# Norm factors as a power on GpSimd, and bias products on row tiles, in a two-layer kernel's projections

### What is the reference?

```python
q = _silu(hs @ Wq + bq).reshape(Bn, Ln, H, DK).transpose(0, 2, 1, 3)
k = _silu(hs @ Wk + bk).reshape(Bn, Ln, H, DK).transpose(0, 2, 1, 3)
v = _silu(hs @ Wv + bv).reshape(Bn, Ln, H, DV).transpose(0, 2, 1, 3)
...
q = q * jax.lax.rsqrt(jnp.sum(q * q, axis=-1, keepdims=True) + 1e-06)
k = k * jax.lax.rsqrt(jnp.sum(k * k, axis=-1, keepdims=True) + 1e-06)
...
g = (hs @ Wg + bg).reshape(Bn, Ln, H, DV)
...
o = o * onorm_w * _silu(g)
```

### Which lines change?

The root on ScalarE and the reciprocal on VectorE are gone. GpSimd adds 1e-6 to the sums and raises them to the power of -0.5, as a tensor of exponents, before it multiplies with the root of beta; ScalarE waits for the sums of the tile before at the squares instead. `bias3`, whose three rows lay on partitions 0 to 2, is stored four times, at partitions 0, 32, 64 and 96, with zeros between. TensorE makes four weight products and then four bias products, each of 32 rows on its own row tile, into four banks; before, each bias product had 128 rows and followed its weight product. A bank is thus released to ScalarE when the four of its set are through.

```diff
@@ SyncE, end of the first stage
-            sp.dma_start(bias3[0:3, :], bias_s).then_inc(bias_in, 16)
+            for r in range(4):
+                sp.dma_start(bias3[32 * r:32 * r + 3, :], bias_s).then_inc(bias_in, 16)
@@ GpSimd
             for i in range(T + 1):
+                if i == 1:
+                    pool.wait_ge(v_prj, 1)
                 if i >= 1:
-                    pool.wait_ge(v_prj, i + 1)
+                    pool.wait_ge(p_red, 3 * i - 1)
+                    pool.tensor_scalar(prj_f[:, i - 1, 0:2 * H0], prj_n[:, (i - 1) % 2, :], 1e-6, None, ALU.add).then_inc(p_std, 1)
+                    pool.wait_ge(p_std, 2 * i - 1)
+                    pool.tensor_tensor(prj_f[:, i - 1, 0:2 * H0], prj_f[:, i - 1, 0:2 * H0], prj_pow[:, :], ALU.pow).then_inc(p_std, 1)
+                    pool.wait_ge(p_std, 2 * i)
                     pool.tensor_tensor(prj_f[:, i - 1, H0:2 * H0], prj_f[:, i - 1, H0:2 * H0], sb_tok[:, i - 1, :], ALU.mult).then_inc(p_sq, 1)
@@ TensorE
-            pe.wait_ge(bias_in, 16)
+            pe.wait_ge(bias_in, 64)
             for i in range(T):
-                for n in range(8):
-                    if i:
-                        pe.wait_ge(p_silu, 8 * (i - 1) + n + 1)
-                    pe.matmul(bank[n], xnT[:, P * i:P * i + P], wproj[:, 512 * n:512 * n + 512], start=True, stop=False)
-                    pe.matmul(bank[n], ones3[:, :], bias3[:, 512 * n:512 * n + 512], start=False, stop=True).then_inc(p_mm, 1)
+                for four in (range(4), range(4, 8)):
+                    for n in four:
+                        if i:
+                            pe.wait_ge(p_silu, 8 * (i - 1) + n + 1)
+                        pe.matmul(bank[n], xnT[:, P * i:P * i + P], wproj[:, 512 * n:512 * n + 512], start=True, stop=False)
+                    for n in four:
+                        rows = slice(32 * (n % 4), 32 * (n % 4) + 32)
+                        pe.matmul(bank[n], ones3[rows, :], bias3[rows, 512 * n:512 * n + 512], start=False, stop=True).then_inc(p_mm, 1)
@@ ScalarE
                         if n == 2:
                             if i:
-                                act.wait_ge(p_red, 3 * i - 1)
-                                act.activation(prj_n[:, (i - 1) % 2, 1, :], prj_n[:, (i - 1) % 2, 0, :], ACT.Sqrt, bias=prj_eps[:, 0:1]).then_inc(p_std, 1)
+                                act.wait_ge(p_red, 3 * i - 2)
                             act.wait_ge(p_silu, 8 * i + 2)
                             act.activation(prj_sq[:, 0, :], prj[:, i % 4, 0:HD], ACT.Square).then_inc(p_sq_q, 1)
                         if n == 4:
+                            if i:
+                                act.wait_ge(p_red, 3 * i - 1)
                             act.wait_ge(p_silu, 8 * i + 4)
                             act.activation(prj_sq[:, 1, :], prj[:, i % 4, HD:2 * HD], ACT.Square).then_inc(p_sq_q, 1)
-            act.wait_ge(p_red, 3 * T - 1)
-            act.activation(prj_n[:, (T - 1) % 2, 1, :], prj_n[:, (T - 1) % 2, 0, :], ACT.Sqrt, bias=prj_eps[:, 0:1]).then_inc(p_std, 1)
@@ VectorE
-            dve.memset(prj_eps[:, :], 1e-6).then_inc(bias_set, 1)
+            dve.memset(prj_pow[:, :], -0.5).then_inc(bias_set, 1)
...
-                if i >= 1:
-                    dve.wait_ge(p_std, i)
-                    prc.link(dve.reciprocal(prj_f[:, i - 1, 0:2 * H0], prj_n[:, (i - 1) % 2, 1, :]))
                 if i < T:
                     dve.wait_ge(p_sq_q, 2 * i + 1)
-                    dve.tensor_reduce(prj_n[:, i % 2, 0, 0:H0], prj_sq[:, 0, :].rearrange("p (h d) -> p h d", d=DK), AX, ALU.add).then_inc(p_red, 1)
+                    if i >= 2:
+                        dve.wait_ge(p_std, 2 * i - 3)
+                    dve.tensor_reduce(prj_n[:, i % 2, 0:H0], prj_sq[:, 0, :].rearrange("p (h d) -> p h d", d=DK), AX, ALU.add).then_inc(p_red, 1)
```

More of the change, by code:

```diff
@@ L153, in layer_kernel @@
         prj = sb("prj", [P, 4, 4 * HD], scope=s2)
-        prj_n = sb("prj_n", [P, 2, 2, 2 * H0], scope=s2)
+        prj_n = sb("prj_n", [P, 2, 2 * H0], scope=s2)
         prj_f = sb("prj_f", [P, T, 3 * H0], scope=s2)
-        prj_eps = sb("prj_eps", [P, 1], scope=s2)
+        prj_pow = sb("prj_pow", [P, 2 * H0], scope=s2)
         vv = sb("vv", [P, T, H0], scope=s2)
@@ L2246, in _ @@
                 if i < T:
-                    for w, dst in ((1, prj_n[:, i % 2, 0, H0:2 * H0]), (2, vv[:, i, :])):
+                    for w, dst in ((1, prj_n[:, i % 2, H0:2 * H0]), (2, vv[:, i, :])):
                         if w == 1:
```

### What did one profiled run look like?

One profiled execution on the slowest core, in us unless ns is written; L12 is line 12 of the kernel. 1 busy time (PEld: TensorE's weight loads), 2 busy tenths in 40 slices (PEclk: granted clock), 3 DMA queues, 4 the chain that ended last, 5 costly groups with the idle time before them and its releaser, 6 DMA issues. The chain is left out here.

```text
span 3349.3 us, 75236 instructions
## 1 busy us (share of the span) xinstructions
PE 2834.7 (85%) x28181; PEld 1958.8 (58%) x28197; DVE 2509.1 (75%) x4548; ACT 1631.8 (49%) x3792; POOL 1238.7 (37%) x1897
## 2 busy tenths in 40 slices
PE   0466999675999999999999999999675759998888
PEld 0354444464777777777777777777574733333223
DVE  8897788894887868787787868866587447777775
ACT  1234999683444443434433434434384425555554
POOL 0000223212565656556565655655474130000000
PEclk9877999797999999999999999999798869999999
DMA  2001665785133232323313232322386211110110
GB/s 57 1 0 41 220 245 235 250 272 119 35 80 70 53 66 66 80 39 79 70 42 78 66 79 40 78 63 67 116 290 195 72 45 20 30 20 20 24 25 26
DMA packets 487650, 290.86 MB, mean 87 GB/s; under 512 B 402899, under 2 KB 447507, under 8 KB 478483
## 3 DMA queue, kind: packets, MB, share of 16 engines
q1 hardware_dynamic: 478070, 256.64, 28.5%
q10 hardware_dynamic: 4608, 16.78, 1.6%
q0 software_dynamic: 4608, 12.59, 1.1%
HBM read 155.92 MB, written 129.99 MB: 85 GB/s over the span
## 5 line engine op out<-in xcount | busy, mean ns | idle before, releaser
L2455 DVE TENSOR_REDUCE mx<-banks 128x2 f32<-128x1024 f32 (+3 forms) x384 | 358.2, 955 | 144.2 <-PE banks L1878 83.8
L2146 ACT ACTIVATE probs<-banks 128x1024 f32<-128x1024 f32 (+3 forms) x384 | 310.2, 811 | 255.9 <-PE banks L1903 141.4
L1131 ACT COPY xs<-banks 64x64 f32<-64x64 f32 (+2 forms) x640 | 166.4, 260 | 397.5 <-PE banks L963 394.5
L832 POOL TENSOR_SCALAR xc<-xc,halves 128x64 f32<-128x64 f32 (+1 forms) x256 | 193.6, 756 | 360.6 <-DVE xc L1311 348.0
L963 PE MATMUL banks<-xc,ssm 64*64 64x16 f32 (+2 forms) x5120 | 250.0, 217 | 37.0 <-issue 35.5
L963 PEld LDWEIGHTS banks<-xc,ssm 64*64 64x64 f32 x5120 | 209.8, 135 | 117.0 <-issue 57.8
L1757 PE MATMUL banks<-wproj,xnT 128*128 128x512 f32 x512 | 264.9, 599 | 1.7 <-DVEq L484 0.6
L1311 DVE SCALAR_TENSOR_TENSOR xc<-xc,halves,banks 64x64 f32<-64x64 f32 (+1 forms) x512 | 160.4, 313 | 111.2 <-PE banks L974 105.1
L1121 ACT COPY ssm<-banks 16x64 f32<-16x64 f32 (+2 forms) x896 | 216.7, 242 | 51.3 <-PE banks L935 39.1
L1156 ACT COPY ah<-banks 128x768 f32<-128x768 f32 x128 | 102.3, 799 | 257.8 <-PE banks L995 257.8
L1620 POOL TENSOR_TENSOR prj_sq<-prj 128x1024 f32<-128x1024 f32 x32 | 77.5, 2423 | 367.9 <-ACT prj L2030 367.9
(11 more groups left out here) (364 smaller groups left out, 6693.6 us busy)
## 6 DMA issues: line engine op xcount, KB each, us to landing
proj_s<-prj SPq DMA_DIRECT2D x32, 2048.0 KB, 6.8
qkv_t<-proj_s SPq DMA_DIRECT2D x32, 1536.0 KB
ka<-proj_s ACTq DMA_DIRECT2D x32, 512.0 KB, 4.9
mem_s<-o_sb SPq DMA_DIRECT2D x32, 512.0 KB, 2.6
om<-mem_s SPq DMA_DIRECT2D x32, 512.0 KB, 3.9
om<-proj_s SPq DMA_DIRECT2D x32, 512.0 KB, 4.9
nblk_s<-ssa POOLq DMA_DIRECT2D x32, 256.0 KB, 4.2
blk_s<-res SPq DMA_DIRECT2D x16, 512.0 KB, 4.0
```

The source lines that it names most:

```text
L832: pool.tensor_scalar(inverse_of(k, lv + 1)[:, :, w:2 * w], inverse_of(k, lv), halves[:, lv, 1:2], None, ALU.mult).then_inc(half_set, 1)
L1131: last = act.copy(xs[right, k % 2, 0:4 * (SUB << lv)], products(k, lv, out_)[right, :])
L2146: act.activation(probs[:, s % 2, :, at:at + w], slot_of((kind, s, k))[:, :, 0:w], ACT.Exp, scale=D1 ** -0.5).then_inc(b_read, 1)
L2455: dve.tensor_reduce(mx[:, s % 2, c, :, t:t + 1].rearrange("p e a -> p (e a)"), slot_of((kind, s, k))[:, :, 0:w], AX, ALU.max).then_inc(a_r ...
```

### How long did it take before?

| | us |
|---|---|
| median of 3 runs | 3349.71 |
| lowest and highest run | 3347.13 and 3361.77 |
| profiled execution | 3351.05 |
| its span | 3349.3 |
| first and last weight product of the projections start at | 322.8 and 603.4 |
| between 463 and 533 us, TensorE, ScalarE, VectorE, GpSimd busy | 69.63, 69.54, 57.03, 21.24 |
| Silu of one to three banks, ended 0.51 us after one another | 0.5 each |
| one square of 1024 columns on ScalarE / on GpSimd | 1.04 / 2.43 |
| root of 32 columns on ScalarE (L2034) | 0.32 |
| reciprocal of 32 columns on VectorE (L2237) | 0.35 |
| sum of 1024 columns into 16 on VectorE (L2240, L2252) | 1.22 |
| factors times root of beta, 16 columns, on GpSimd (L1614) | 0.22 |

### Did it help?

Slower: a run takes 3.5% more time than it did.

The changed kernel takes 3465.61 us, the median of 8 runs (3462.71 to 3472.33), against 3346.76 us for the kernel before (8 runs). The ratio is 1.0351, with a 95% interval of 1.0335 to 1.0368: some 118 us slower. The first instruction behind the projections and their stores (L1183, VectorE) starts at 739.4 us instead of 625.9 us, while the projections begin at 322.1 us instead of 322.8 us. So 113 of the 118 us lie in this stage; the other 5 us lie behind it, in code that the change does not touch.

The account below looks back on a forecast made before the run. The prediction had TensorE bound the projections once ScalarE was relieved, at 7.4 us per tile instead of 8.78 us. Over 32 tiles that saves 44 us, 41 us after waits, giving 3309 us, between 3297 and 3332 us.

Parts of the forecast that it names:

- three operations on 32 or 16 columns should: In the projections' loop, GpSimd's part for the norm factors was expected to stay under about 2.7 us per tile.
- the loop and its limit: Projections: sum over k, add, power, product, scaling, next sum; holds 7.4 us if GpSimd's part stays under about 2.7 us.
- The adverse case: Projections: slow power, GpSimd's part 5.5 us, loop 10.1 us per tile, kernel about 3391 us; chance of slower 0.06.
- ScalarE's relief: In the projections, ScalarE loses two table loads of 1.28 us and a 0.32 us root per tile, falling to some 5.9 us.
- TensorE's term: In the projections, weight passes 8 x 0.85 us plus two overlapping sets of four bias products at 0.3 us: 7.4 us per tile.
- waits around VectorE: In the projections, waits between VectorE, 95% full, and other engines take back a few us, cutting the gain from 44 to 41 us.

### Why was the prediction wrong?

**The main cause.** The power on GpSimd takes 5.46 us for 32 columns, in a loop that each tile must go round: sum over k on VectorE, factors on GpSimd, scaling on VectorE, sum over k of the next tile. The loop takes 1.30 + 6.17 + 4.96 = 12.43 us, against 8.78 us per tile before, and over the 31 turns between the first and the last scaling the 3.65 us more make 113 us. That is what the projections lost, of 118 us in all; the other 5 us, in code behind them that is the same in both kernels, stay unexplained. With the factors on GpSimd but the bias products as before, the kernel took 3468 us; with the bias products on row tiles but the factors as before, 3356 us, against 3351 us for the kernel before in the same series; with a product in the power's place, and all else as changed, 3323 us.

**The step that failed: "three operations on 32 or 16 columns should" take under 2.7 us.** The prediction found the loop and its limit, but no row priced the power, and it was taken for an operation like its neighbours. An addition on the same 32 columns measured 0.30 us and a product 0.25 us; the power measured 5.46 us, over twenty times the product. GpSimd's part was thus 6.17 us, and the chance of 0.06 for slower was too small for a kernel whose deciding term had no price.

**The adverse case was named, but its sum was short.** It set 5.5 us for GpSimd's part and gave 10.1 us per tile and 3391 us. The part measured 6.17 us, since an addition, a product and the waits stand around the power, and the scaling 5.03 us instead of 3.35 us. Of the 2.4 us that the sum lacked, the longer scaling is 1.7 us and GpSimd's part 0.7 us. So the turn took 12.43 us and the kernel 3466 us.

**The lengthened scaling was not foreseen.** With the late factors, GpSimd's square of v starts 0.07 us before VectorE's scaling in every tile but the last, which has no square beside it, and the scaling takes 1.68 us longer than alone. That is part of the 3.65 us; without it the turn would still be 10.75 us by the sum, so the power makes the kernel slower either way. When the square was held until the scaling had ended, the scaling measured 3.36 us, but the square then stood in the loop: a turn took 11.68 us and the kernel 3444 us instead of 3466 us. The Trainium skill, "SBUF — State Buffer", section "SBUF: two separate sides", states that the port pair shared by the two engines is an exclusive lock, taken for a whole instruction by whichever starts first, also against a VectorE operation with two inputs in SBUF. The traces agree in both directions. The scaling lost 1.68 us when the square, with 1.82 us left to run, came first. The square took 2.43 us instead of 1.89 us in the kernel before, where the scaling came first.

**ScalarE's relief was right, and did not matter.** It was expected to fall to some 5.9 us per tile. Both table loads of 1.28 us and the root are gone, and in 70 us it is busy for 32.29 instead of 69.54 us, which is 5.7 us in a tile of 12.43 us. With the power the loop bounds.

**TensorE's term was mis-sized.** The prediction gave four bias products on row tiles 0.3 us and a tile 7.4 us. With the product in the power's place TensorE bounds, and a set of four of the eight banks takes 3.96 us: eight passes of the weights 0.43 us apart, and 0.52 us for the four bias products and the change to them and back. They do run side by side, four records in 0.39 us. But their weights are loaded 0.76 us after the load before ended, where the load for a whole bias product came after 0.24 us. Why the load comes so late was not tested. So the row tiles save 0.68 us of 8.6 us per tile, not 1.2 us. A tile of 7.92 us instead of 7.4 us makes 17 us in 32 tiles. This is why even the variant with a cheap product takes 3323 us instead of the 3309 us predicted, which had allowed 3 us for waits around VectorE; TensorE was never idle there. And this saving shows only once ScalarE no longer bounds: with the row tiles alone the time was 1.0007 times that of the kernel before.

### What carries over to other kernels?

An operation moved to another engine needs a measured duration on that engine before its place in a loop is judged; the length of its neighbours is no price for it: here 0.25 us and 5.46 us stood beside each other for the same 32 columns. Write the loop down as a sum, ask how large the unpriced term may be, and let the chances say that it is unpriced. And when GpSimd and VectorE are about to work on SBUF, the engines' common memory, at the same time, look which of the two operations starts first: here 0.07 us decided which of them was the longer one.

### What did the runs show of the hardware?

A power of 128 x 32 float32 on GpSimd with a tensor of exponents takes 5.46 us in every tile (5.457 to 5.472), and a product of the same shape 0.252 us. The Trainium skill, "GPSIMD Engine Reference", section "3.1 Elementwise — side-by-side cycle accounting", measures some 2.6 cycles per element for a tensor addition; an estimate by that figure at the page's 1.2 GHz is 0.07 us for 32 columns beside the dispatch. The product's 0.252 us lies 0.18 us above that estimate, the power's 5.46 us some 5.4 us. How the power's time divides between a fixed part and a part per column was not measured.

The sums on VectorE were not slowed by the power beside them: they took 1.20 and 1.21 us while it ran, 1.22 us before. A memset on GpSimd did not hold up the scaling either: the last scaling of the changed kernel began 0.10 us after a memset of 5.86 us and took 3.36 us.
